# Four layers of attention and experts: slots zeroed in long rows, output rows packed by tile, the first attention's order, and constants ahead of the first addition

**Profile.** How to read it: one execution, slowest core, us unless ns; L and a number is a source line. 1 busy time by engine, 2 the same in 40 slices (tenths; PEclk the granted TensorE clock), 3 DMA queues, 4 the chain that set the end, 5 groups by cost and what they waited for, 6 DMA issues and landing times. The chain is left out here.

```text
span 1501.0 us, 26509 instructions
## 1 busy us (share of the span) xinstructions
PE 1070.1 (71%) x7498; PEld 887.9 (59%) x7499; DVE 859.4 (57%) x3106; ACT 601.7 (40%) x1071; POOL 583.9 (39%) x751
## 2 busy tenths in 40 slices
PE   0416645947999966947999729999999877738740
PEld 0115634836788746936887407888877765526640
DVE  0236675437888553337998386777887215654432
ACT  0111101333666611233776436777777522213320
POOL 0101134224432034325442268677776501552226
PEclk9955555977999967977999969999999987768985
DMA  8940001151000001140000000000000003011112
GB/s 289 290 108 21 18 9 36 51 202 66 16 16 5 1 16 40 47 159 15 16 15 2 1 0 1 1 1 0 0 1 1 1 19 118 32 33 46 50 50 75
DMA packets 85561, 70.18 MB, mean 47 GB/s; under 512 B 16305, under 2 KB 81233, under 8 KB 83922
## 3 DMA queue, kind: packets, MB, share of 16 engines
q10 hardware_dynamic: 36880, 36.01, 7.3%
q1 hardware_dynamic: 44482, 24.52, 5.6%
q0 software_dynamic: 4096, 8.40, 1.9%
HBM read 39.95 MB, written 28.84 MB: 46 GB/s over the span
## 5 line engine op out<-in xcount | busy, mean ns | idle before, releaser
L1978 POOL TENSOR_SCALAR pk_ones_y<-pkw_iota,pk_y_t 128x128 f32<-128x128 f32 x256 | 228.7, 911 | 86.7 <-DVE pk_y_t L2147 73.0
L1670 ACT ACTIVATE h_p_t<-h_st_ps 128x512 f32<-128x512 f32 x256 | 148.3, 600 | 72.6 <-PE h_st_ps L1453 69.8
L1402 POOL CAST h_k_alone<-h_k_rows 32x512 fp32r<-32x512 f32 x128 | 78.3, 611 | 150.4 <-PE h_st_ps L1453 101.1
L1439 PE MATMUL h_sn_ps<-h_k_alone,h_q_rows 128*128 128x256 f32 x512 | 125.4, 331 | 9.2 <-DVE h_neg_max L1782 4.7
L1453 PE MATMUL h_st_ps<-h_q_less,h_k_alone 128*128 128x256 f32 x512 | 127.0, 332 | 2.0 <-ACT h_p_t L1670 1.9
L2018 PEld LDWEIGHTS pk_g_ps<-pk_by_token,pk_ones_y 128*128 128x128 f32 x1024 | 115.6, 192 | 0.4
L2018 PE MATMUL pk_g_ps<-pk_by_token,pk_ones_y 128*128 128x64 f32 x1024 | 115.2, 275 | 0.0
L1782 DVE CUSTOM_DVE_ANT_0 h_masked<-h_sn_ps,h_mask_q 128x256 f32<-128x256 f32 x256 | 96.1, 421 | 29.7 <-PE h_sn_ps L1439 24.9
L1439 PEld LDWEIGHTS h_sn_ps<-h_k_alone,h_q_rows 128*128 128x128 f32 x512 | 84.7, 203 | 31.0 <-DVE h_neg_max L1782 12.2
L2008 PE MATMUL pk_d_ps<-pk_xn_t,pkw_down 128*128 128x256 f32 x384 | 91.0, 394 | 14.2 <-ACT pk_acts L2046 14.2
L1453 PEld LDWEIGHTS h_st_ps<-h_q_less,h_k_alone 128*128 128x128 f32 x512 | 89.5, 193 | 8.2 <-ACT h_p_t L1670 3.7
(11 more groups left out here) (423 smaller groups left out, 2509.1 us busy)
## 6 DMA issues: line engine op xcount, KB each, us to landing
slots_x<-all_zeros ACTq DMA_DIRECT2D x1, 8704.0 KB, 41.6
slots_y<-all_zeros ACTq DMA_DIRECT2D x1, 8704.0 KB, 73.4
f_w<-in_f_w ACTq DMA_DIRECT2D x4, 2048.0 KB, 10.0
f_w<-in_f_w ACTq DMA_DIRECT2D x1, 4096.0 KB, 12.4
f3e_xs<-slots_x SPq DMA_DIRECT2D x40, 64.0 KB, 1.8
slots_y<-f3e_ys SPq DMA_DIRECT2D x40, 64.0 KB, 1.6
h_place<-in_heads_place SPq DMA_DIRECT2D x2, 1024.0 KB, 4.9
h_ctx_t<-in_ctx_t SPq DMA_DIRECT2D x16, 128.0 KB, 2.3
```

The source lines that it names most:

```text
L1402: last = nc.gpsimd.tensor_copy(k_alone[rows, c % 2, gp * 2:gp * 2 + 2, hh, :], k_rows[rows, gp * 2:gp * 2 + 2, :])
L1439: last = nc.tensor.matmul(sn_ps[n % 2][:, g, :], q_rows[:, c % 2, gp * 2 + g, qt * P:(qt + 1) * P], k_alone[:, c % 2, gp * 2 + g, hh, :], ...
L1670: nc.scalar.activation(p_t[:, n % 8], st_ps[n % 2][:], ACT.Exp, scale=hw.scale).then_inc(p_ready, 1)
L1978: last_one = nc.gpsimd.tensor_scalar(out=ones_y[:, j, 1, group, :], in0=iota[:], scalar1=y_t[:, 1, group:group + 1], scalar2=None, op0=ALU ...
```

**Old kernel.**

| what | value |
| --- | --- |
| time, median of 3 (lowest, highest) | 1503.3 us (1500.77, 1504.77) |
| profiled execution, its span | 1502.89 us, 1501.0 us |
| 10.0 to 53.1 us: DMA share, GB/s; VectorE busy | 0.99, 319; 2.67 us |
| 53.1 to 100.0 us (gates): TensorE, VectorE, ScalarE busy | 17.53, 13.30, 11.10 us |
| 100.0 to 207.0 us (attention 0): TensorE, VectorE, ScalarE, GpSimd busy | 63.16, 72.99, 11.86, 16.02 us |
| the same stretch: granted clock | 0.50 |
| one turn there: GpSimd power of 128x8 | 1637 ns |
| GpSimd memset 128x8192 | 6925 ns |

**Computes.**

```python
x = x + _L0_xattn_ref(_layernorm(x), ctx, ctx, ...)     # 4 heads of 32, gated (below)
x = x + _L0_ffn_ref(_layernorm(x), ...)                 # mixture, top 1
x = x + _L1_xattn_ref(_layernorm(x), ctx, ctx, mask)    # 16 heads of 8
x = x + _L1_ffn_ref(_layernorm(x), ...)                 # mixture, top 1
x = x + _L2_xattn_ref(_layernorm(x), ctx, ctx, ...)     # 16 heads of 8
x = x + _L2_ffn_ref(_layernorm(x), ...)                 # experts found by product keys, and an MLP
x = x + _L3_xattn_ref(_layernorm(x), ctx, mask, ...)    # one head
x = x + _L3_ffn_ref(_layernorm(x), ...)                 # mixture, top 2

# core of _L0_xattn_ref, per sequence and head; ig, fg are products of [q, k, v] with gate weights
log_f = log_sigmoid(fg); pcs = pad(cumsum(log_f))
log_D = where(causal, pcs[:, None] - pcs[None, :], -inf)[1:, 1:] + ig[None, :]
max_log_D = max(log_D, axis=-1); D = exp(log_D - max_log_D)
C = (q @ k.T / sqrt(32)) * D
h = (C / (maximum(abs(C.sum(-1)), exp(-max_log_D)) + 1e-6)) @ v
out = layernorm(h over its 32 columns) * (1 + ln_weight)
# core of a mixture: logits = x @ router + b; top k experts; sum of their outputs by score
```

**Patch.**

- Zero fill: only `slots_x` is filled, from a zeroed buffer of 2,176 columns, 8 pieces of 8,704 bytes for each of 128 partitions. GpSimd zeroes that buffer first, and ScalarE's queue waits for it. `slots_y` is not filled.
- Output rows: tile s of the experts goes to rows s*128 and on of `slots_y`, which now has as many rows as there are tiles. The routing keeps the choice and the slot of every token, and after the table six more VectorE steps turn each slot into its packed row for the gather.
- First attention: VectorE makes the arguments for the next sequence right after the product, and no longer within the output steps; the last three output steps (by the deviation, by the scale, added to x) move from VectorE to GpSimd; queries are copied two sequences ahead.
- Heads layers: the constant buffers are set ahead of the first addition to x.

```diff
@@ -308,6 +310,7 @@
         @block.scalar
         def _(act):
             act.wait_ge(const_in, 48)
+            act.wait_ge(nil_set, 1)
             later_loads(act)
             act.sem_inc(xn_t_ready, 2)
...
@@ -431,15 +437,26 @@
                     apart(pool)
                 nc.gpsimd.tensor_copy(q_t[:, j, :], xn_t[:, bass.ds(b * S, S)]).then_inc(q_ready, 1)
 
+            def last_steps(b):
+                steps = Steps(pool, x_steps, b, 3)
+                steps.link(nc.gpsimd.tensor_tensor(h[:], h[:], rstd[:].unsqueeze(2).to_broadcast([P, TB * MH, MD]), ALU.mult))
+                flat = h[:].rearrange("p (t h) d -> p t (h d)", t=TB)
+                steps.link(nc.gpsimd.tensor_tensor(flat, flat, ln_scale[:].unsqueeze(1).to_broadcast([P, TB, D]), ALU.mult))
+                steps.link(nc.gpsimd.tensor_tensor(x[:, bass.ds(b * TB, TB), :], x[:, bass.ds(b * TB, TB), :], flat, ALU.add))
+                steps.close()
+
             def turn(b, j, now, before, ahead):
-                if ahead:
-                    queries(b + 1, 1 - j)
+                if now and (not isinstance(b, int) or b + 2 < B):
+                    queries(b + 2, j)
                 if before:
                     pool.wait_ge(var_ready, b)
                     pool.wait_ge(rstd_ready, b)
                     nc.gpsimd.tensor_tensor(rstd[:], var[:], power[:], ALU.pow).then_inc(rstd_ready, 1)
+                    pool.wait_ge(rstd_ready, b + 1)
+                    last_steps(b - 1)
 
             queries(0, 0)
+            queries(1, 1)
             turns(pool, turn)
 
...
@@ -471,9 +488,9 @@
                 later.then_inc(g_read, 1)
                 steps.close()
 
-            def output(b, meanwhile):
-
-                steps = Steps(dve, steps_done, b, 13)
+            def output(b):
+
...
@@ -482,6 +499,8 @@
                 steps.link(nc.vector.tensor_tensor(den[:, :, 0], o_ps[:, :, MD], den[:, :, 0], ALU.max))
                 steps.link(nc.vector.tensor_scalar(out=den[:], in0=den[:], scalar1=1e-6, scalar2=None, op0=ALU.add))
                 steps.link(nc.vector.reciprocal(den[:], den[:]))
+                if not isinstance(b, int) or b > 0:
+                    dve.wait_ge(x_steps, b * 3)
                 nc.vector.tensor_tensor(h[:], o_ps[:, :, 0:MD], den[:].to_broadcast([P, TB * MH, MD]),
                                         ALU.mult).then_inc(out_read, 1)
                 dve.wait_ge(out_read, b + 2)
...
@@ -492,12 +511,6 @@
                 steps.link(nc.vector.tensor_reduce(var[:], sq[:], AX.X, ALU.add))
                 nc.vector.tensor_scalar(out=var[:], in0=var[:], scalar1=1.0 / MD, scalar2=LN_EPS,
                                         op0=ALU.mult, op1=ALU.add).then_inc(var_ready, 1)
-                meanwhile()
-                dve.wait_ge(rstd_ready, b + 2)
-                steps.link(nc.vector.tensor_tensor(h[:], h[:], rstd[:].unsqueeze(2).to_broadcast([P, TB * MH, MD]), ALU.mult))
-                flat = h[:].rearrange("p (t h) d -> p t (h d)", t=TB)
-                steps.link(nc.vector.tensor_tensor(flat, flat, ln_scale[:].unsqueeze(1).to_broadcast([P, TB, D]), ALU.mult))
-                steps.link(nc.vector.tensor_tensor(x[:, bass.ds(b * TB, TB), :], x[:, bass.ds(b * TB, TB), :], flat, ALU.add))
                 steps.close()
 
             def turn(b, j, now, before, ahead):
@@ -508,10 +521,10 @@
                     dve.wait_ge(d_ready, b + 1)
                     nc.vector.scalar_tensor_tensor(out=c[:, j], in0=s_ps[:, :, 0:W], scalar=MSCALE, in1=d_exp[:, j],
                                                    op0=ALU.mult, op1=ALU.mult).then_inc(c_ready, 1)
-                if now and not before:
+                if now and ahead:
                     arguments(b + 1, 1 - j)
                 if before:
-                    output(b - 1, lambda: arguments(b + 1, 1 - j) if ahead else None)
+                    output(b - 1)
 
             turns(dve, turn)
...
@@ -595,6 +608,8 @@
 MIX1 = Mixture("f1", 1, 512, True, False)
 MIX3 = Mixture("f3", 2, 256, True, True)
 SLOTS = (E * NT + AHEAD * 2) * P
+MOST_TILES = MIX3.tiles
+ZERO_COLS = SLOTS // 8
 ROUTER, BIAS, IOTA_E, FIRST_SLOTS, BASES, TILE_STARTS = 0, E, 3 * E, 4 * E, 5 * E, 6 * E
 ROUTE_CONST = 6 * E + NT
 
...
@@ -767,26 +786,27 @@
 
     def place(self, dve, c):
         nc, K, r = self.nc, self.mix.k, self.steps
+        tiles = slice(c * TB, (c + 1) * TB)
         dve.wait_ge(self.both_ready, c + 1)
         nc.vector.tensor_tensor(self.taken[:, 1 - c % 2, 0, :], self.taken[:, c % 2, 1, :], self.seen(c)[:, 1, :],
                                 ALU.add).then_inc(self.taken_ready, 1)
         dve.wait_ge(self.counted, c + 1)
         ranked = self.bank(c)[:, S + TB * E:S + 2 * TB * E].rearrange("p (t e) -> p t e", e=E)
         for k in range(K):
-            r.step(nc.vector.tensor_tensor(self.picked[:, k], self.chosen[:, c % 2, k], ranked, ALU.mult))
+            r.step(nc.vector.tensor_tensor(self.picked[:, k], self.chosen[:, k, tiles, :], ranked, ALU.mult))
         r.settle()
-        r.link(nc.vector.tensor_reduce(self.slot[:], self.picked[:], AX.X, ALU.add))
-        nc.vector.tensor_copy(self.hold.slot[:, :, c * TB:(c + 1) * TB], self.slot[:]).then_inc(self.placed, 1)
+        r.link(nc.vector.tensor_reduce(self.slot[:, :, tiles], self.picked[:], AX.X, ALU.add))
+        nc.vector.tensor_copy(self.slot_x[:, :, tiles], self.slot[:, :, tiles]).then_inc(self.placed, 1)
         dve.wait_ge(self.taken_ready, c + 1)
 
     def scatter(self, pool, c):
         pool.wait_ge(self.placed, c + 1)
         if c == 0:
-            pool.wait_ge(Memory.zeroed, 32)
+            pool.wait_ge(Memory.zeroed, 16)
         for t in range(c * TB, (c + 1) * TB):
             for k in range(self.mix.k):
                 self.nc.gpsimd.indirect_dma_start(
-                    out=self.slots_x[:, :], out_offset=bass.IndirectOffsetOnAxis(ap=self.hold.slot[:, k, t:t + 1], axis=0),
+                    out=self.slots_x[:, :], out_offset=bass.IndirectOffsetOnAxis(ap=self.slot_x[:, k, t:t + 1], axis=0),
                     in_=self.xn[:, t, :], in_offset=None).then_inc(Memory.scattered, 16)
 
     def scattered(self, pool):
...
@@ -834,7 +854,18 @@
         r.link(nc.vector.tensor_reduce(self.start[:], self.jumped[:], AX.X, ALU.add))
         r.link(nc.vector.scalar_tensor_tensor(out=self.start[:], in0=self.columns(ROUTE_CONST, tiles), scalar=float(P),
                                               in1=self.start[:], op0=ALU.mult, op1=ALU.add))
-        r.link(nc.vector.tensor_scalar(out=hold.start[:], in0=self.start[:], scalar1=0.0, scalar2=None, op0=ALU.max))
+        r.step(nc.vector.tensor_scalar(out=hold.start[:], in0=self.start[:], scalar1=0.0, scalar2=None, op0=ALU.max))
+        r.link(nc.vector.tensor_tensor(self.skipped[:], self.n_tiles[:], self.ends[:], ALU.subtract))
+        r.link(nc.vector.scalar_tensor_tensor(out=self.skipped[:], in0=self.skipped[:], scalar=float(P),
+                                              in1=self.columns(BASES, E), op0=ALU.mult, op1=ALU.add))
+        by_k = [P, self.mix.k * NT, E]
+        r.link(nc.vector.tensor_tensor(self.moved[:].rearrange("p k t e -> p (k t) e"),
+                                       self.chosen[:].rearrange("p k t e -> p (k t) e"),
+                                       self.skipped[:].unsqueeze(1).to_broadcast(by_k), ALU.mult))
+        r.link(nc.vector.tensor_reduce(self.skip[:].rearrange("p k t -> p (k t)"),
+                                       self.moved[:].rearrange("p k t e -> p (k t) e"), AX.X, ALU.add))
+        r.link(nc.vector.tensor_tensor(self.skip[:], self.slot[:], self.skip[:], ALU.subtract))
+        r.link(nc.vector.tensor_copy(hold.slot, self.skip[:]))
 
     def scores(self, dve):
...
@@ -976,9 +1007,8 @@
                     load(t + AHEAD - 1, (b + AHEAD - 1) % AHEAD)
                 if of(t, 3, where):
                     s, r = t - 3, (b - 3) % AHEAD
-                    first = sync.value_load(hold.start[0:1, bass.ds(s, 1)], min_val=0, max_val=SLOTS - P)
                     sync.wait_ge(y_ready, s + 1)
-                    sync.dma_start(slots_y[bass.ds(first, P), :], ys[:, r, :]).then_inc(row_out[r], 16)
+                    sync.dma_start(slots_y[bass.ds(s * P, P), :], ys[:, r, :]).then_inc(row_out[r], 16)
 
...
@@ -1140,7 +1170,7 @@
         for t in range(b * TB, (b + 1) * TB):
             for k in range(self.mix.k):
                 self.nc.gpsimd.indirect_dma_start(
-                    out=self.back[:, k, t, :], out_offset=None, in_=self.slots_y[:, :],
+                    out=self.back[:, k, t, :], out_offset=None, in_=self.slots_y[0:self.mix.tiles * P, :],
                     in_offset=bass.IndirectOffsetOnAxis(ap=self.hold.slot[:, k, t:t + 1], axis=0)
                 ).then_inc(Memory.gathered[t], 16)
...
@@ -1802,8 +1832,8 @@
                 m.step(nc.vector.tensor_tensor(max_rows[:, 1, :, :, MAX_ROW + 1], neg_max[:, 1], max_high[:, 1].bitcast(F32), ALU.subtract))
```

(41 more changed lines are left out.)

**Effect.** Change in run time: -5.0%.

The changed kernel takes 1428.34 us, the median of 4 runs (1424.03 to 1429.92), against 1504.03 us for the kernel before on the same chip. The ratio is 0.9497, with a 95% interval of 0.9479 to 0.9515: 5% faster, and 75.7 us less.

What follows compares the result with a forecast made beforehand. The prediction took ScalarE's queue to bind at the start, VectorE and TensorE in turn in the first attention, and TensorE to pace the experts. Sum: 1503.3 - 36 - 22 - 7 + 3 = 1441 us, range 1421 to 1459.

Steps and rivals of the forecast that it cites:

- the two large terms: Start of the kernel, minus 36 us, and the six turns of attention 0 with their tail, minus 22 us.
- Two smaller steps: Experts: fixed output address worth nothing countable; heads layers: constants set early, minus 7 us.
- the case without a gain: Whole kernel: long rows cut up at issue, queue still held 38 us, turn still 12.85 us; 1504 us, within 0.3%: 0.02.
- The main cause, ScalarE's queue: Kernel start: the second fill issue's 38.12 us hold on ScalarE's queue goes nearly whole; minus 36 us.
- a backlog of the DMA engines: Row copies after the gates: weights and one fill, some 13 MB, keep DMA engines busy, maybe giving a few us back.
- Long rows or one fill fewer: Fill at the start: 1,024 pieces in place of 34,816 and half the bytes, together ending nearly all the hold.
- First attention: Attention 0: argument steps and exponential leave the loop, 9 us a turn for 12.85; 23 less 1 for GpSimd's tail, minus 22.
- Fixed output addresses: Experts' output stores: worth nothing countable, since TensorE paces the experts.
- Constants ahead of the first addition: Each heads layer: constants held VectorE 5 us before normalisation; about 3.5 us comes back in each, minus 7 us.
- The table's six steps: End of three routings: six new steps of 0.2 to 0.4 us each, partly under the last scatter; plus 3 us.

**Why the prediction was right, and where it missed.**

The forecast was 1441 us, 1421 to 1459; the kernel took 1428.3 us (ratio 0.9497). The direction was right, and so were the two large terms in size. Two smaller steps were wrong, on opposite sides: some 15 us came from a step that was put at nothing, and 7 us that were counted on did not come. So the number is nearer than its steps: without those 7 us the forecast would have been 1448 us, 20 us off. The time named for the case without a gain, 1504 us, does not follow from the forecast's own terms either, which give 1503.3 - 7 + 3 = 1499 us.

**The main cause, ScalarE's queue (forecast 36 us, measured 39.0).** Before, the issue of the second zero fill held ScalarE's queue for 38.12 us. Behind it in ScalarE's program stand its first activation and the semaphore that lets TensorE start, so both engines began at 53.13 us, and VectorE idled for 35.55 us until TensorE had read what it had made so far. (The forecast had both waiting for the activation; the trace has TensorE released by that semaphore.) After, ScalarE's table load starts at 14.91 us. With the old pair of short-row fills put back alone the issue held 38.08 us again and the kernel took 1464.45 us, 36.1 more. Whether the same fills, issued later in ScalarE's program or by another engine, would have served as well was not tried.

The stage gained 38.2 us at ScalarE's start, lost 3.0 and gained 3.8. It lost 3.0 because before, VectorE had normalised two sequences during the hold: from ScalarE's start to the first copy of gate rows it now takes 26.0 us in place of 23.0. It gained 3.8 in those copies, where the forecast kept a few us for a backlog of the DMA engines and so had the sign wrong: the backlog was there before too, and longer. The second fill landed at 88.2 us (14.83 + 73.4) and the last gate rows at 88.7, 12.6 us after the first copy was issued; now the one fill lands at 48.9 us (14.05 + 34.8) and the rows at 49.7, after 8.8 us. With one fill in 512-byte rows they came 6.8 us later than that and the kernel took 1434.23 us.

The Trainium skill, DMA: Bandwidth & Descriptors, section Issuing engines are not separate DMA queues, says that what a sequencer spends to initiate a DMA is usually small relative to the DMA itself. The trace of before departs from that: the second fill's issue took 38.12 us of the 73.4 us from issue to landing, though one such fill without a second behind it took 0.55 us to issue. The same page, section Why small descriptors are slow (HBM only), puts a fixed cost on every packet of a DMA; the runs agree in direction, with 43.1 us for a fill in 512-byte rows and 34.8 us in pieces of 8,704 bytes.

**Long rows or one fill fewer.** The forecast named both and did not part them. One fill in short rows issued in 0.55 us; two fills in long pieces held the queue for 7.85 us and the kernel took 1438.94 us. So the dropped fill does away with the hold by itself, and the long pieces are worth the 5.9 us that separate 1434.23 from 1428.34.

**First attention (forecast 22 us, measured 22.9).** The total was right by two misses that cancel: a turn took 8.5 us on average where 9 was taken, so that six turns gained 25.8 us in place of 23, and the stretch behind the last product grew by 2.9 us where 1 was taken (16.3 to 19.2; VectorE waits 1.56 and 3.24 us there for TensorE's last output products). The mechanism as told was right in part: arguments that follow the product take the output steps out of the chain, but ScalarE's exponential was not in the chain that bound the turn. That chain was arguments, spread row on TensorE, output products, output steps, arguments; before, the product was done at 129.3 us and VectorE then idled 3.00 us for the output products. With the arguments alone put back among the output steps, and the last three steps still on GpSimd, a turn took 12.9 us, VectorE idled 3.00 us for the output products again, and the kernel took 1451.44 us, 23.1 more. So the move to GpSimd without the new order gains nothing. What it is worth beside the new order was not tried; VectorE would then wait for the power and do the steps itself, 1.64 us and three times 0.42 us by the trace of before, and it is busy for 7.7 us of a turn of 8.35 us already.

**Fixed output addresses (forecast nothing, measured about 15 us in experts 0 and 3): the step that failed.** The step said that TensorE paces the experts. In layers 0 and 3 SyncE did: it read a row start from the table ahead of every load and every store, each read with its issue took about 1.25 us, and two of them are 2.5 us, the time of a tile in experts 3 (2.48 us). With one unused read put back the kernel took 1438.36 us, 10.0 more, and experts 0 and 3 went from 61.5 and 104.4 us to 65.8 and 113.3, close to the 66.4 and 114.8 of before. So it is the read that cost, in the main: by the traces it makes 13.2 of the 15.3 us, and what is left for the packed rows and the fixed address as such is 2.1 us, or up to 5 if the medians' 10.0 us is taken. The sign was in the waits of SyncE's queue before: one wait for a result in some 34 tiles. In experts 1, with wider matrices, SyncE waited 14 times even before, a tile took 2.8 us before and after, and the gain was 0.9 us.

**Constants ahead of the first addition (forecast 7 us, measured none): the other step that failed.** The step took VectorE's idle time before the first addition as free. But the constants wait for one of the block's last loads, by the trace the mask, which lands some 8 us after the block's start, later than the gathered rows: the addition slid from 6.9 to 10.3 us after the start and the next gathers from 9.8 to 13.2. The first heads layer lost 1.5 us, the second gained 1.0. With the constants put back after the addition the kernel took 1424.86 us, no slower.

**The table's six steps (forecast 3 us lost, measured 1.6 at most).** The two routings lost 0.2 and 1.2 us, and the last attention with its routing 0.2. In the first routing VectorE used to be done with the table 2.6 us before the next block started and is now done 1.5 us before it (188.0 for 189.5 us), so a part of the steps fills time in which VectorE was idle.

Sum by stages: 39.0 + 22.9 + 16.2 (all experts) - 0.5 (heads) - 1.6 (routings) - 0.4 (keyed layer and rest) = 75.6 us. The clock has no part in the two largest terms: the 38.2 us at the start are a hold of a queue, and the granted clock of the first attention was 0.50, the 1.2 GHz level, before and after.

**What to carry to other kernels.**

An issue row in a DMA queue with a long duration is a stall of the engine that owns the queue: look at what that engine does next, and keep large fills with many short rows, above all a second one behind a first, off the queue of a compute engine. Look too at what stands behind them in that engine's program: a semaphore that another engine waits for is held up with it. For a loop, follow the chain around one turn across the engines before pricing a move; here three steps moved off VectorE gained nothing while the chain stood, and the order that broke it was needed for all of the 22.9 us. An engine that only issues DMAs can pace a loop too: compare the spacing of its issues with the loop's period, and look whether it ever waits. Before work is moved into idle time, check that its own inputs are there by then.

**What the runs showed of the hardware that was not expected.**

- Two fills of 17,408 rows of 512 bytes behind four loads: the first issue took 0.47 to 0.54 us, the second 38 us. Two fills of 1,024 pieces with the same bytes: 0.69 and 7.85 us. The hold shrinks with the number of pieces and does not vanish, so neither the rows nor the bytes alone tell it. With short rows it ended at 53.0 us, 2.9 us before the first fill landed; with long pieces at 22.5 us, 25 us before. What the queue counts stays open.
- A read of one value from the table by SyncE, with the issue behind it, spaced its DMA issues by 1.25 us, while the issue itself took 0.33 to 0.36 us.
- While a fill drained, SyncE's copies of gate rows, from the second on, took 1.24 to 1.51 us each to issue with one fill of short rows and 1.19 to 1.50 us with two fills of long pieces; in the changed kernel, near the end of its one fill, the last three took 0.62.
- With one fill and the DMA engines busy throughout, 317 GB/s were moved from 30 to 40 us and 290 from 44 to 54 us where it went in rows of 512 bytes, and 429 from 30 to 40 us where it went in pieces of 8,704 bytes.
